# Rings of three K and V slots per sequence, with new orders and PSUM banks, in a two-block macaron transformer

## What was changed

`KT`, `Vb` and `Va` keep three tiles per sequence in a ring in place of four, so a slot is written again after three tiles and not after a whole pass; the waits that guard slots name other units. All places in the four compute engines' orders and all banks are other ones. The DMA queue's order, the loads and every operation stay. Of the tables only the places of the first steps are shown (the first number of a row is unit 0's, the second unit 1's):

```diff
+SLOTS = 3
+RING = SEQS * SLOTS
 PE_AT = {
-    UNIT: dict(qk="1 2 12 15 26 29 45 58 79 82 100 111 127 133 152 169 212 219 224 236 252 265 271 281 288 318 321 334 "
-         values="4 6 8 14 18 22 33 50 84 86 104 115 130 151 157 168 213 222 225 228 254 255 268 286 293 325 327 337 "
-         turn_q="3 11 21 27 41 53 63 68 88 90 118 128 136 160 170 187 223 226 243 250 259 282 287 300 307 324 338 "
-         turn_k="7 19 28 36 48 59 69 85 92 103 119 132 142 161 167 191 227 231 247 256 274 280 294 301 320 330 341 "
-         scores="10 23 31 38 56 65 74 95 96 108 126 134 147 164 174 194 230 234 249 261 277 291 296 305 323 333 346 "
+    UNIT: dict(qk="1 2 10 13 23 33 43 57 79 84 100 110 126 131 154 169 212 218 225 235 253 263 271 281 291 318 324 "
+         values="6 8 15 16 21 22 37 41 80 90 118 128 129 137 162 165 220 221 226 227 251 256 264 267 288 319 320 "
+         turn_q="4 12 20 34 35 58 59 67 92 98 106 127 136 152 168 191 223 224 237 247 260 285 286 297 308 328 335 "
+         turn_k="7 14 26 36 53 62 64 87 93 103 119 132 145 161 170 190 228 229 243 255 274 287 293 301 323 332 "
+         scores="9 19 29 40 55 65 66 94 95 107 125 135 147 164 178 194 231 233 248 258 278 294 295 304 329 334 "
...
-    NORMS: dict(y0_T="0 5 9 17 206 221 242 262"),
-    ONCE: dict(bias_of_w1="13"),
+    NORMS: dict(y0_T="0 5 11 30 208 219 246 259"),
+    ONCE: dict(bias_of_w1="3"),
...
 POOL_AT = {
-    UNIT: dict(rotate_q="3 10 18 22 33 41 47 54 64 68 80 89 95 108 114 121 133 140 144 154 160 171 175 181 193 202 205 "
-         rotate_k="6 13 20 26 35 43 49 59 65 69 85 90 97 109 116 122 134 141 148 157 162 172 176 189 199 203 208 "
-         clamp="4 9 19 24 34 40 42 52 67 71 82 87 96 104 113 125 135 138 146 152 164 168 178 185 192 204 209 220 "
+    UNIT: dict(rotate_q="5 11 18 27 30 42 45 54 66 73 80 91 97 99 110 123 134 136 145 153 161 170 173 184 191 202 210 219 "
+         rotate_k="6 12 19 28 32 44 46 55 67 74 86 92 98 107 116 124 135 137 146 154 162 171 174 185 192 203 211 "
+         clamp="4 9 16 22 33 40 47 60 63 69 81 90 95 105 114 121 133 138 144 156 167 172 175 186 196 204 205 218 "
...
     ONCE: dict(rest_wq="0",
-         rest_wk="2",
-         rope_rest="11",
-         rope_1="60")}
+         rest_wk="1",
+         rope_rest="3",
+         rope_1="34")}
...
-                sp.wait_ge(pe_O, due(2 * (u.n - PASS + SEQS + 1)))
-                sp.dma_start(Va[0:64, u.seq, u.tile], Vb[0:64, u.seq, u.tile]).then_inc(done, 16)
+                sp.wait_ge(pe_O, due(2 * (u.n - RING + SEQS + 1)))
+                sp.dma_start(Va[0:64, u.seq, u.slot], Vb[0:64, u.seq, u.slot]).then_inc(done, 16)
...
-                act_once.wait_ge(pe_O, due(2 * (u.n - PASS + 1)))
-                if u.n >= PASS:
-                    act_once.wait_ge(moved[u.seq][u.tile], moves_done(u.tile, u.n // PASS))
+                act_once.wait_ge(pe_O, due(2 * (u.n - RING + 1)))
+                if u.n >= RING:
+                    m = u.m - SLOTS
+                    act_once.wait_ge(moved[u.seq][m % TPS], moves_done(m % TPS, m // TPS + 1))
...
-                act_once.wait_ge(pe_S, due(u.n - PASS + SEQS + 1))
+                act_once.wait_ge(pe_S, due(u.n - RING + SEQS + 1))
```

More of the change, by code:

```diff
@@ L56 @@
[L56 to L63, removed]
@@ L64 @@
-    NORMS: dict(y0_T="0 5 9 17 206 221 242 262"),
-    ONCE: dict(bias_of_w1="13"),
-    LAST: dict(turn_x="163 186 207 220 412 422 426 428")}
-ACT_AT = {
[L68 to L97, removed]
@@ new lines @@
+    UNIT: dict(qk="1 2 10 13 23 33 43 57 79 84 100 110 126 131 154 169 212 218 225 235 253 263 271 281 291 318 324 "
+            "337 339 348 360 373",
+         values="6 8 15 16 21 22 37 41 80 90 118 128 129 137 162 165 220 221 226 227 251 256 264 267 288 319 320 "
+            "327 353 362 389 390",
+         turn_q="4 12 20 34 35 58 59 67 92 98 106 127 136 152 168 191 223 224 237 247 260 285 286 297 308 328 335 "
+            "345 357 368 384 385",
+         turn_k="7 14 26 36 53 62 64 87 93 103 119 132 145 161 170 190 228 229 243 255 274 287 293 301 323 332 "
+            "340 354 355 374 388 391",
+         scores="9 19 29 40 55 65 66 94 95 107 125 135 147 164 178 194 231 233 248 258 278 294 295 304 329 334 "
+            "347 358 369 379 392 393",
+         probs_0="17 27 44 46 70 72 88 102 111 115 139 142 166 171 187 201 234 239 257 269 283 298 307 311 342 344 "
+            "363 366 376 394 399 402",
+         probs_1="18 28 45 48 71 73 89 105 114 116 141 143 167 172 188 202 238 240 261 270 284 299 310 312 343 346 "
+            "364 367 377 395 401 403",
+         times_v0="24 31 49 51 74 76 96 108 121 123 148 150 174 176 192 204 241 244 265 272 289 302 314 316 349 351 "
+            "370 380 382 397 406 408",
+         times_v1="25 32 50 52 75 77 97 109 122 124 149 151 175 177 193 205 242 245 266 273 290 303 315 317 350 352 "
+            "371 381 383 398 407 409",
+         turn_o="38 39 54 60 81 82 112 113 133 134 156 157 182 183 206 207 249 250 276 277 305 306 321 322 356 "
+            "359 386 387 400 404 412 413"),
@@ new lines @@
+    PAIR: dict(out_proj="42 63 86 117 140 159 185 209 254 279 309 325 361 396 410 416",
+         mid="47 68 91 120 144 163 189 210 262 282 313 330 365 405 414 419",
+         norm_T="56 78 99 130 153 179 195 214 268 292 326 336 372 411 417 422",
+         hidden="61 83 101 138 155 181 197 216 275 296 331 338 375 415 420 425",
+         down="69 85 104 146 158 184 200 217 280 300 333 341 378 418 421 427"),
+    BETWEEN: dict(x_T="173 196 211 230",
+         gates="180 198 215 232",
+         back="199 213 236 252"),
@@ new lines @@
+    NORMS: dict(y0_T="0 5 11 30 208 219 246 259"),
+    ONCE: dict(bias_of_w1="3"),
+    LAST: dict(turn_x="160 186 203 222 423 424 426 428")}
+ACT_AT = {
+    UNIT: dict(squares="7 8 19 22 34 48 56 62 78 83 97 103 116 120 139 153 193 200 211 224 240 251 259 267 274 294 299 "
+            "311 314 323 332 342",
+         values="13 18 27 28 31 32 49 50 84 93 112 118 122 129 145 148 206 207 213 215 243 244 252 257 278 295 "
+            "301 302 324 333 354 355",
+         norms="10 17 25 33 45 57 64 77 85 92 102 114 123 136 143 159 204 209 222 239 255 264 265 276 289 303 "
+            "304 321 322 329 340 347",
+         copy_q="15 21 35 42 43 63 67 70 90 96 107 117 126 138 151 171 214 217 230 236 250 270 271 281 286 307 "
+            "309 320 328 338 348 349",
+         copy_k="16 24 36 44 58 68 69 86 91 99 113 121 133 144 154 170 216 219 233 241 260 273 275 283 297 306 "
+            "315 325 326 343 352 353",
+         exps_0="26 37 52 54 71 73 87 100 108 110 128 131 149 156 168 179 221 226 246 256 268 280 288 291 316 318 "
+            "334 336 345 356 358 360",
+         exps_1="30 38 53 55 72 74 88 101 109 111 130 132 150 157 169 180 225 227 249 258 269 282 290 292 317 319 "
+            "335 337 346 357 359 361",
+         copy_out="46 47 60 65 80 81 105 106 124 125 141 142 163 164 184 185 237 238 262 263 284 285 296 298 330 "
+            "331 350 351 362 363 366 367"),
+    PAIR: dict(hi="5 12 23 40 75 89 104 135 188 205 235 248 266 287 312 327",
+         mid_norm="59 76 94 115 134 152 173 194 253 272 293 308 339 364 369 372",
+         copy_norm="61 79 95 119 137 160 174 195 254 277 300 310 341 365 370 373",
+         gelu="66 82 98 127 140 162 177 197 261 279 305 313 344 368 371 374"),
+    BETWEEN: dict(copy_x="158 176 192 218",
+         gate_tanh="161 178 196 220",
+         decays="165 181 198 223",
+         multiplier="167 183 202 228",
+         prefixes="166 191 208 231",
+         keep_x="155 175 189 212",
+         keep_x2="190 201 232 245",
+         x_root="147 172 186 210"),
+    NORMS: dict(copy_y0="4 11 20 39 187 203 234 247",
+         y_root="0 9 14 29 182 199 229 242"),
@@ L98 @@
     ONCE: dict(round_wq="1",
-         round_wk="4",
+         round_wk="2",
          round_wv="6",
[L101 to L104, removed]
+         round_next="41",
+         half_bias="146",
+         exp_of_a="3",
+         gain_of_w1="51")}
 POOL_AT = {
-    UNIT: dict(rotate_q="3 10 18 22 33 41 47 54 64 68 80 89 95 108 114 121 133 140 144 154 160 171 175 181 193 202 205 "
-                  "214 219 227 235 243",
-         rotate_k="6 13 20 26 35 43 49 59 65 69 85 90 97 109 116 122 134 141 148 157 162 172 176 189 199 203 208 "
-                  "218 222 233 242 248",
-         clamp="4 9 19 24 34 40 42 52 67 71 82 87 96 104 113 125 135 138 146 152 164 168 178 185 192 204 209 220 "
[L111 to L119, removed]
@@ L120 @@
-    PAIR: dict(lo="1 8 16 28 58 74 91 106 131 136 155 166 180 197 215 228",
-         inverse_std="45 55 73 92 105 119 128 132 163 182 201 211 239 257 258 259"),
+    UNIT: dict(rotate_q="5 11 18 27 30 42 45 54 66 73 80 91 97 99 110 123 134 136 145 153 161 170 173 184 191 202 210 219 "
+            "221 228 243 245",
+         rotate_k="6 12 19 28 32 44 46 55 67 74 86 92 98 107 116 124 135 137 146 154 162 171 174 185 192 203 211 "
+            "220 222 236 244 246",
```

(131 more changed lines are left out.)

32 lines of the change are left out of this document (removed).

## The computation

```python
x = x + 0.5 * ffn(layernorm(x))        # x: 16 x 512 x 128
x = x + recurrence(layernorm(x))
x = x + 0.5 * ffn(layernorm(x))

def layer(x, ...):                     # ffn = two of these
    q, k, v = split(shift_token(x) @ wqkv, 3)          # 8 heads of 64
    q, k = rotary_xpos(l2norm(q) * qs, l2norm(k) * ksc)
    o = local_attention(q, k, v)       # windows of 64, own and previous window
    x = x + o @ wo
    h = layernorm(shift_token(x)) * lg + lb
    a, g = split(h @ w1 + b1, 2)       # 341 each
    return x + (a * gelu(g)) @ w2 + b2

def recurrence(x, ...):
    gate_x, gate_a = sigmoid(x @ ig_w + ig_b), sigmoid(x @ ag_w + ag_b)
    a = exp(-8 * gate_a * softplus(a_param))
    w = x * gate_x * sqrt(1 - a * a) / prefix           # prefix: cumprod(a), shifted, clipped
    return prefix * cumsum(w, axis=1)
```

## The kernel as it stood

| | before |
|---|---|
| median of 3 runs | 361.2 us |
| span of the profiled execution, slowest core | 359.9 us |
| spans of all 8 cores | 357.9 to 359.9 us |
| TensorE matmuls busy | 333.2 us (93%) |
| VectorE busy | 309.6 us (86%) |
| ScalarE busy | 270.1 us (75%) |
| GpSimd busy | 247.4 us (69%) |
| rotation of q or k on GpSimd (L919), mean of 64 | 1.287 us |
| chain of waits that ended last: TensorE, VectorE, GpSimd | 68%, 14%, 6% |

### Profiler output for the unedited kernel

One profiled execution on the slowest core, in us unless ns is written; L12 is line 12 of the kernel. 1 busy time (PEld: TensorE's weight loads), 2 busy tenths in 40 slices (PEclk: granted clock), 3 DMA queues, 4 the chain that ended last, 5 costly groups with the idle time before them and its releaser, 6 DMA issues.

```text
span 359.9 us, 9940 instructions; the slowest of 8 cores (357.9 to 359.9 us)
## 1 busy us (share of the span) xinstructions
PE 333.2 (93%) x3544; PEld 273.4 (76%) x3544; DVE 309.6 (86%) x1063; ACT 270.1 (75%) x587; POOL 247.4 (69%) x387
## 2 busy tenths in 40 slices
PE   0589999999999999999788889999999999999995
PEld 0468788888888888877565568788888788889973
DVE  3999999978997986988899999998969999886563
ACT  3488687868885887689879996968859896785551
POOL 4497899997858867645034887886878699993310
PEclk9998999999999999999999999999999999999999
DMA  6953200001011101100010400200101111100001
GB/s 158 315 170 75 47 17 18 0 4 43 19 31 31 30 9 27 31 2 1 2 30 1 92 2 14 48 17 17 32 3 30 31 32 32 31 15 19 2 15 44
DMA packets 8865, 13.84 MB, mean 38 GB/s; under 512 B 1264, under 2 KB 3952, under 8 KB 8816
## 3 DMA queue, kind: packets, MB, share of 16 engines
q1 hardware_dynamic: 8816, 13.21, 14.3%
HBM read 5.23 MB, written 0.52 MB: 16 GB/s over the span
## 4 chain that ended last, share of the span: by engine, by line
PE 68%; DVE 14%; POOL 6%; issue 4%; ACT 4%; DMA 2%; SPq 0%; DVEq 0%; ACTq 0%; POOLq 0%
PE banks L539 18%; PE banks L624 10%; PE banks L588 8%; PE banks L604 6%; PE banks L565 6%; PE banks L515 5%; PE banks L640 5%; PE banks L517 4%; PE banks L516 4%; DVE S L1020 2%; DVE rsin L1002 2%; POOL S L945 2%; POOL rot L919 2%; DVE ss L1009 2%; DVE rot L1002 2%
## 5 line engine op out<-in xcount | busy, mean ns | idle before, releaser
L919 POOL TENSOR_TENSOR rot<-rot,rsin 128x512 f32<-128x512 f32 x64 | 82.1, 1287 | 13.3 <-DVE rsin L1002 13.1
L1020 DVE CUSTOM_DVE_ANT_0 S<-banks,cst,rn 128x128 f32<-128x128 f32 x256 | 72.3, 346 | 5.6 <-PE banks L566 4.6
L945 POOL TENSOR_TENSOR S<-S,mn 128x512 f32<-128x512 f32 x64 | 66.3, 1041 | 15.0 <-DVE mn L1020 14.5
L515 PE MATMUL banks<-wqkv_hi,hT 128*128 128x512 f32 x96 | 45.0, 469 | 5.4 <-POOL hT_lo L912 3.3
L720 ACT ACTIVATE sq<-banks 128x512 f32<-128x512 f32 x64 | 36.8, 599 | 16.9 <-PE banks L517 14.0
L756 ACT ACTIVATE PT<-banks 128x512 f32<-128x512 f32 x64 | 36.9, 598 | 11.7 <-PE banks L539 11.5
L624 PE MATMUL banks<-mT,w 128*128 128x256 f32 (+1 forms) x192 | 44.7, 382 | 0.9 <-ACT mT L699 0.9
L1002 DVE TENSOR_TENSOR rot<-banks,rope 128x512 f32<-128x512 f32 x64 | 43.5, 680 | 2.4 <-ACT sq L720 1.5
L1002 DVE TENSOR_TENSOR rsin<-banks,rope 128x512 f32<-128x512 f32 x64 | 43.5, 680 | 0.0
L705 ACT ACT_TABLE_LOAD x30 | 38.5, 1283 | 3.5 <-POOL Va L907 3.0
L539 PE MATMUL banks<-cst,rot 128*128 128x128 f32 x256 | 38.1, 275 | 3.0 <-DVE rsin L1002 1.1
(11 more groups left out here) (134 smaller groups left out, 800.2 us busy)
## 6 DMA issues: line engine op xcount, KB each, us to landing
Va<-Vb SPq DMA_DIRECT2D x56, 130.0 KB, 2.3
w_in<-in_wqkv SPq DMA_DIRECT2D x3, 256.0 KB, 6.0
w_in<-in_wqkv SPq DMA_DIRECT2D x1, 768.0 KB, 10.0
w<-in_w SPq DMA_DIRECT2D x2, 341.0 KB, 7.7
xs<-in_x SPq DMA_DIRECT2D x4, 128.0 KB, 6.8
wo<-in_wo SPq DMA_DIRECT2D x1, 512.0 KB, 6.7
rope<-in_consts SPq DMA_DIRECT2D x1, 512.0 KB, 9.7
out<-xs SPq DMA_DIRECT2D x4, 128.0 KB, 1.9
```

What stands on the lines that cost most here:

```text
L515: pe.matmul(o, hi, wqkv_hi[:, u.layer, cols], start=True, stop=False)
L919: pool.tensor_tensor(c4[:, heads], c4[:, heads], s4[:, heads, 1::-1, :], ALU.add).then_inc(po_add, 1)
L945: pool.tensor_tensor(s4, s4, least, ALU.subtract).then_inc(po_S, 1)
L1020: m = dve.tensor_tensor_reduce(S[:, u.par, half, h % 4, :], banks[bank_of("scores", u.n, e)][:, P * j:P * (j + 1)], mask, rn[:, u.n % 4, h ...
```

## Timing with the edit

The edit cost 2.8% of the run time.

The changed kernel takes 371.55 us (median of 4 runs, 371.37 to 371.92) against 361.52 us before on the same chip: the ratio is 1.028, 95% interval 1.0263 to 1.0297, so 10.0 us slower. That is outside the range of the prediction, on the side that was forecast.

The account below looks back on a forecast made before the run. Past the fill TensorE was taken to bound the kernel. At the start 5 us of idling and 1 us for late rotations were lost, about 1 us came back later: 366.0 us, range 361.8 to 369.5 us.

Parts of the forecast that it names:

- the two waits: At the start, GpSimd's rope scaling waits for its load to about 20.9 us, TensorE's bias product for gate weights to 21.3 us.
- the rings cost nothing: Rings of three slots only add waits on units four and six earlier, which this schedule finished long before.
- the two early steps: GpSimd's scaling of remaining rope tiles, place 11 to 3, and TensorE's bias product for w1, place 13 to 3.
- TensorE has no work from about 13.5 us: TensorE at the start: idle nearly 8 us until the gate weights land, where before it idled about 2.6 us.
- the loss is 6 us: Loss at the start: 5 us of added TensorE idling and 1 us more waiting for the late rotations.
- the late rotations: GpSimd's rotations of unit 0, behind the rope scaling: 1 us more of TensorE waiting, first turn of q near 24.3 us.
- the bias product itself only changes its place: TensorE's bias product for w1 moves to right after the first two projections; no loss counted for the product itself.
- the later gap: TensorE from 180 to 210 us, busy for 24.98 us; about 1 of the 6 us lost was expected back there.

## Afterwards

### Why the prediction was right on the two waits and wrong on their price

The main cause of the outcome: the new order of the first units runs the bias product for w1 (24 products of one column each on TensorE), and on GpSimd the scaling of the remaining rope tiles, ahead of unit 0's attention, where both wait for loads that land near 21 us. The first turn of q (TensorE's transposition of the rotated q of unit 0) began at 26.19 us in place of 16.14 us, the first row minimum of the scores on VectorE 10.3 us late, and the kernel took 371.55 us in place of 361.52 us: a delay of unit 0 passes nearly one to one to the end. With the order of the start put back on every engine and the rest new the kernel took 363.73 us; with the two steps moved ahead in the old orders it took 375.06 us.

- That the rings cost nothing, since their waits name units long done: right. With the rings alone the kernel took 362.74 us beside 362.52 us.
- That the two early steps are held by the late loads: right, within 0.5 us. The loads were to land near 20.9 and 21.3 us; the steps began at 21.35 and 21.61 us. That is luck in part: the loads were issued 1.2 and 1.0 us later than before and took 0.9 and 0.8 us less.
- That TensorE has no work from about 13.5 us and idles nearly 8 us: wrong. The two projections are 12 products, 0.43 us apart on the slowest core, and lasted to 17.3 us; it idled 4.13 us.
- That the loss is 6 us, reckoned by TensorE's idle time (5 us more idle, 1 us for the late rotations): this is the step that failed. The prediction itself had the first turn begin at 24.3 us, 8.2 us late, and should have summed by that: what passed to the end was the delay of unit 0's chain, 10.05 us, not the idle time of one engine. The measured idle time would have given even less.
- That the bias product itself only changes its place: wrong. It had run at 25.61 us, behind the first scores; now it stands ahead of the first turn and is on the chain. And it took 4.72 us where 2.44 us had been its length before, since TensorE's clock was low. This took the turn from about 24.7 us, when the rotated q was there, to 26.19 us.
- That about 1 us comes back in the later gap: nearly, 0.7 us. The gated products were 10.3 us late at the first pair and 9.6 us at the last; the new later orders are about as good as the old.

So the 10.05 us of the first turn are 5.5 us from its old start to the start of the bias product, which the loads set, and 4.6 us for the product. But other delays lie beside that one, and the longest hides the others. With the product alone put back behind the scores, the first turn still began at 25.00 us, behind GpSimd's scaling. With the scaling alone put back it began at 25.90 us, behind the product. With both put back it began at 19.23 us, 3.1 us later than in the kernel before: VectorE's rotation factors for unit 0 now stand behind statistics and a sum of squares, and the small steps for the recurrence ahead of them end later, too. The prediction looked at GpSimd and TensorE alone. In the change itself this third delay did not hold the turn, and no run moved VectorE's steps alone, so what it would cost at the end is not shown.

With the orders kept and each step waiting only for the load that it reads, the kernel took 367.84 us: 3.5 us back for the waits, 6.5 us still lost. Putting the two steps back behind unit 0's scores and the second unit's rotations gave 371.99 us, hardly a gain, because VectorE's sum behind the product kept its early place and then waited 7.5 us for it, ahead of the first row minimum: a step moved on one engine alone takes its wait along to the next.

The lower clock is a part of the loss, and the cores of the changed kernel show how large a part. On all eight the first turn began between 25.96 and 26.38 us. On cores 0 and 1 the products of 512 columns were 0.23 us apart again from about 30.6 us, where 0.43 us is the lower level, the first row minimum began at 32.4 and 32.2 us, and the spans from first to last instruction were 367.6 and 367.3 us. On the other six the lower clock lasted to 34 us or longer, the row minimum began at 33.9 to 34.3 us, and the spans were 369.2 to 369.6 us. So about 2 us of the slowest core's loss go with the clock behind the first turn. Ahead of it the product took 2.3 us longer, of which at most 1.5 us could come back, since GpSimd had the rotated q only at about 24.7 us. Filling TensorE's wait with products left the time at 371.65 us, but did not keep the clock up, so no run has the whole start at the upper clock.

```profile
30.60 0.40 PE L530 MATMUL banks<-wqkv_hi,hT_lo 128*128 128x512 f32 x1
30.84 0.40 PE L531 MATMUL banks<-wqkv_lo,hT 128*128 128x512 f32 x1
...
32.39 0.35 DVE L1035 CUSTOM_DVE_ANT_0 S<-banks,cst,rn 128x128 f32<-128x128 f32 x1
```

These rows are of core 0; on core 7, the slowest, the first row minimum began at 34.12 us.

### What to carry to other kernels

Judge a new order by the first unit's chain: find the first instruction that every later unit follows, see when it starts, and take its delay as the delay of the end where an engine is full behind it, as TensorE is here (29.99 of the 30 us from 90 to 120 us). That TensorE idles later did not help here: it was busy for 23.81 of the 30 us from 180 to 210 us, and 0.7 of 10.3 us came back. A step that waits for a load belongs behind all work that does not need it, on every engine that it touches, its consumer and its bank included; one semaphore that counts five loads makes a step wait for the last of them. Where an engine's idle time and the delay of the chain gave different sums, the chain decided. And when the step that ends last is moved away, look for the next one under it: here the product, the scaling and the rotation factors each held the first turn by themselves.

### What the runs showed of the hardware

TensorE's granted clock was low for far longer than TensorE waited. Busy time by stretch of the kernel before, slowest core:

```profile
10.00:20.00 10.00, 7.10 (x24) 4.88 (x24) 9.57 (x29) 5.26 (x15) 5.83 (x9) 1.00 0.95 315
20.00:30.00 10.00, 9.07 (x80) 7.67 (x81) 9.61 (x33) 8.24 (x20) 9.38 (x13) 0.90 0.42 114
```

and after:

```profile
10.00:20.00 10.00, 5.49 (x12) 3.79 (x12) 9.35 (x34) 4.26 (x10) 1.93 (x2) 1.00 0.85 269
20.00:30.00 10.00, 7.62 (x34) 6.83 (x35) 4.89 (x12) 2.86 (x10) 7.38 (x11) 0.55 0.28 86
```

A granted clock near 0.5 is the level of 1.2 GHz. After, the products ran at it from 21.6 us to about 34 us, behind a wait of 4.13 us. It was not this wait that brought the clock down on the slowest core: the 12 products ahead of it were 0.43 us apart to the last, so the clock had not risen yet. On cores 0 and 1 it had, to 0.23 us apart, and behind the wait the bias product took 4.72 us there too.

Before, there was no wait: on the slowest core a stretch at the lower level, 28.05 to 31.4 us, began right behind the bias product, whose 24 matmuls have one column each.

```profile
25.61 2.44 PE L659 MATMUL banks<-small,w 128*128 128x1 f32 x24
27.91 0.67 PE L515 MATMUL banks<-wqkv_hi,hT 128*128 128x512 f32 x1
28.38 0.63 PE L516 MATMUL banks<-wqkv_hi,hT_lo 128*128 128x512 f32 x1
```

That the thin products cause it is not shown. On cores 1, 2 and 7 of the same execution the products behind the same bias product stay 0.23 us apart; on core 2 the granted clock is 1.00 from 28 to 31.4 us, where it is 0.50 on the slowest.

```profile
25.21 2.45 PE L659 MATMUL banks<-small,w 128*128 128x1 f32 x24
...
27.84 0.39 PE L516 MATMUL banks<-wqkv_hi,hT_lo 128*128 128x512 f32 x1
28.07 0.39 PE L517 MATMUL banks<-wqkv_lo,hT 128*128 128x512 f32 x1
```

The column of the granted clock is not to be trusted at the start of a program: it reads 1.00 from 10 to 20 us in both kernels, while the first products of 512 columns start 0.43 us apart, which is 1.2 GHz (512 columns in 0.43 us); later ones start 0.23 us apart.

The Trainium skill, in "TensorE: Matmul & The Clock Gate", under "What's actually happening", says that "the default state is throttled, and activity releases the throttle." The trace agrees: the first products of both kernels are 0.43 us apart, and in the kernel before they come 0.23 us apart from 14.5 us, while TensorE is still at the same two projections.
